# Height transform on row sums and differences, weights queued behind x, modes mixed by halves

## The edit

Rows h and h+128 are first added and subtracted on chip: VectorE makes the sums and GpSimd the differences (the last difference is VectorE's). The even frequencies are projected from the sums, the odd ones from the differences, each in one matmul of 32 output rows in place of two accumulated ones of 64; their number stays. The 8 weight chunks move to SyncE's queue behind the last x group, and the first 5 loads for the convolution behind them. The weights are laid out by halves of the output channels: chunks 0 to 3 make half 0, chunks 4 to 7 half 1. Each mixing fill now evicts 128 x 512, ScalarE issues the stores (4 per chunk, 24 partitions x 8 runs of 512 bytes each) and, between fills, the loads of half 0; half 0 becomes rows inside `modes`, half 1 at the start of `images`, after the first convolution's x part.

```diff
-    WEIGHTS_AT = {-6: (0,), -4: (1,), -3: (2, 3), -2: (4, 5, 6), -1: (7,)}
+    WEIGHT_PLACES = (4, 5, 0, 1, 2, 3, 6, 7)
...
+def load_kept(queue, t, mixed_dram, b, h, ys):
+
+    for y in ys:
+        got = mixed_dram[h, y, b].rearrange("p q j y o -> (p q) j y o")[0:2 * NX, :, y]
+        (to_q, size), (to_j, tiles), (to_o, run) = got.ap
+        both = bass.AP(tensor=got.tensor, offset=got.offset,
+                       ap=[[to_q, size], [to_j, tiles], [to_q * NX, 2], [to_o, run]])
+        queue.dma_start(t["kept"][HALF * h:HALF * h + HALF, :, :, y], both).then_inc(t["kept_in"][h], 16)
...
+def rows_of_half(pe, t, put, h, i):
+
+    half = slice(HALF * h, HALF * h + HALF)
+    for o in range(ROWS_O):
+        for q in range(BANKS):
+            rows_q = t["inv_h"][half, :].rearrange("p (f u q e) -> p q u e f", f=2, q=BANKS, e=2)
+            mm = pe.matmul(put[NY * q:NY * q + NY].rearrange("p (n o) -> p n o", o=ROWS_O)[:, :, o],
+                           t["kept"][half, :, :, :, ROWS_O * i + o].rearrange("p j r a -> p (j r a)"),
+                           rows_q[:, q], start=True, stop=True)
+    return mm
...
+        def fold(engine, g, u, s):
+
+            engine.wait_ge(x_in[g % BUFS], 16 * (g // BUFS) + 16)
+            if g >= 2:
+
+                engine.wait_ge(h_done, 2 * (g - 2) + u + 1)
+            last = s == 1 and g + 1 == groups and u == 1
+            engine.tensor_tensor(folded[:, g % 2, s, u], xin[:, g % BUFS, 0, u], xin[:, g % BUFS, 1, u],
+                                 ALU.subtract if s else ALU.add
+                                 ).then_inc(last_difference if last else differences_made if s else sums_made, 1)
...
# SyncE
+            for k, place in enumerate(WEIGHT_PLACES):
+                if place < BUFS:
+                    folded_groups(sp, groups - BUFS + place + 1)
+                elif k > BUFS:
+                    sp.wait_ge(h_done, 2 * groups)
+                sp.dma_start(wts[k].rearrange("p q y o -> p (q y o)"), a["mode_w"][k]).then_inc(w_in[k], 16)
+            sp.wait_ge(w_in[chunks - 1], 16)
             for i in range(X_EARLY):
                 sp.dma_start(t["xin"][:, i].rearrange("p f q -> p (f q)"), a["x_conv"][0, i]
                              ).then_inc(t["x_in"][i], 16)
+            sp.wait_ge(modes_stored[1], 16 * TILES * FIRST_HALF)
+            load_kept(sp, t, mixed_dram, 0, 1, (0, 1))
...
# TensorE, along_h
-                    for j in range(2):
-                        for s in range(2):
-                            c0 = 4 * u + 2 * j
-                            mm = pe.matmul(psum[NPP * j:NPP * j + NPP, 2 * n + u, :], fwd_h[:, s, :],
-                                           xin[:, g % BUFS, c0:c0 + 2, W * s:W * s + W],
-                                           start=(s == 0), stop=(s == 1))
+                    for s in range(2):
...
+                        for j in range(2):
+                            at = NPP * (2 * j + s)
+                            mm = pe.matmul(psum[at:at + NPP, 2 * n + u, :], fwd_h[:, s, :],
+                                           folded[:, n, s, u, 2 * W * j:2 * W * j + 2 * W], start=True, stop=True)
...
# TensorE, mixing
+            for m in range(FILLS):
+                k, part = divmod(m, 2)
+                if part == 0:
                     pe.wait_ge(w_in[k], 16)
+                if m >= SLOTS:
+
+                    pe.wait_ge(mode_copied, m - SLOTS + 1)
+                for e in range(PER_BANK):
...
+            pe.wait_ge(t["kept_in"][0], 16 * YS)
+            for i in range(SPEC_UNITS):
+                rows_of_half(pe, t, psum[:, SLOTS + i, :], 0, i).then_inc(rows_made, 1)
...
# ScalarE
+            for m in range(FILLS):
+                act.wait_ge(mode_done, m + 1)
+                put = mixed[m // 2][:, PER_BANK * (m % 2):PER_BANK * (m % 2) + PER_BANK].rearrange("p q m -> p (q m)")
+                act.activation(put, psum[:, m % SLOTS, :], ACT.Copy).then_inc(mode_copied, 1)
+                if m % 2 == 1:
+                    act.wait_ge(mode_copied, m + 1)
+                    for j in range(TILES):
+                        store_modes(act, m // 2, j)
+                if m == FILLS // 2 + 1:
+                    act.wait_ge(modes_stored[0], 16 * TILES * FIRST_HALF)
+                    load_kept(act, t, mixed_dram, 0, 0, range(YS))
+            act.wait_ge(modes_stored[1], 16 * TILES * FIRST_HALF)
+            load_kept(act, t, mixed_dram, 0, 1, (2, 3))
...
# TensorE, images
-            for kind, i, slot in ahead:
-                conv_or_rows(0, kind, i, slot)
+            convolve_x(0, 0)
+            pe.wait_ge(kept_in[1], KEPT_LOADS * 16)
+            for i in range(SPEC_UNITS):
+                rows_of_half(pe, k, psum[:, SLOTS + i, :], 1, i).then_inc(rows_made, 1)
+            pe.wait_ge(rows_copied, SPEC_UNITS)
+            convolve_modes(0, 0)
+            convolve_x(0, PAIR)
+            convolve_modes(0, PAIR)
```

More of the change, by code:

```diff
@@ L22 @@
 NX = NY = 2 * MODES
-NP, NPP = 2 * MODES + 1, 64
+PARITY = MODES + 1
+NPP = 32
 TILES = 4
@@ L61, in schedule @@
 def schedule():
-    ahead = [("rows", k, k % SLOTS) for k in range(SPEC_UNITS)] + [("conv", k, k % SLOTS) for k in range(CONV_AHEAD)]
+    ahead = [("conv", k, k % SLOTS) for k in range(CONV_AHEAD)]
     order = [("conv", k, k % SLOTS) for k in range(CONV_AHEAD, ROW_UNITS)] + [("group", 0, 0)]
@@ L96, in uses_of_slots, with rows_to_sbuf @@
     return uses
[L99 to L110, removed]
+def load_kept(queue, t, mixed_dram, b, h, ys):
[14 more added lines that the diff above has]
+    return mm
+def rows_to_sbuf(t, h, i):
+    return t["spec_rows"].rearrange("p n (h u o) -> p u h n o", h=2, o=ROWS_O)[:, i, h]
 def modes(nc, psum, a, t, mixed_dram, batch):
@@ L116, in modes @@
     BUFS = 4
-    XS = 4
+    XS = 8
     groups = batch * C // GROUP
     per_image = C // GROUP
-    chunks = NX // XS
+    chunks = 2 * NX // XS
     PRODUCTS = 3
[L122 to L127, removed]
-    WEIGHTS_AT = {-6: (0,), -4: (1,), -3: (2, 3), -2: (4, 5, 6), -1: (7,)}
+    ROWS_OUT = YS * batch * PRODUCTS
+    ON_CHIP = HALF_O * YS
+    PER_BANK = 4
+    FILLS = 2 * NX // PER_BANK
+    FIRST_HALF = chunks // 2
+    WEIGHT_PLACES = (4, 5, 0, 1, 2, 3, 6, 7)
+    SLOTS_OF_K = [PARITY * (k % 2) + k // 2 for k in range(MODES + 1)]
+    SLOTS_OF_K += [PARITY * (k % 2) + (MODES + k) // 2 for k in range(1, MODES + 1)]
     K_BANKS = ((0, 16, 6), (16, 32, 7), (32, 33, 4))
@@ L136, in sem @@
             return ctx.enter_context(nc.semaphore(name))
-        xin = t["image"][:, 0:HL * W // 2].rearrange("p (n c q) -> p n c q", n=BUFS, c=GROUP)
-        chunk_places = t["image"].rearrange("p (n q y o) -> p n q y o", n=chunks, q=XS, o=C)
-        wts = [chunk_places[:, (k + chunks // 2) % chunks] for k in range(chunks)]
+        xin = t["image"][:, 0:HL * W // 2].rearrange("p (n s u q) -> p n s u q", n=BUFS, s=2, u=2)
+        folded = t["image"][:, 3 * HL * W // 4:].rearrange("p (n s u q) -> p n s u q", n=2, s=2, u=2)
+        chunk_places = t["image"].rearrange("p (n q y o) -> p n q y o", n=chunks, q=XS, o=HALF_O)
+        wts = [chunk_places[:, place] for place in WEIGHT_PLACES]
         fwd_h, fwd_w = sb("fwd_h", [P, 2, NPP]), sb("fwd_w", [P, 2, NY])
@@ L163, in modes @@
         mode_done, mode_copied = sem("mode_done"), sem("mode_copied")
-        modes_stored = sem("modes_stored")
+        modes_stored = [sem(f"modes_stored{h}") for h in range(2)]
+        rows_made, rows_copied = sem("rows_made"), sem("rows_copied")
         block = ctx.enter_context(nc.Block())
@@ L182, in store_modes, with folded_groups @@
         def store_modes(queue, n, j):
-            queue.dma_start(mixed_dram[STORED * n:STORED * n + STORED, j].rearrange("q m e -> m q e"),
-                            mixed[n][NY * j:NY * j + ROWS_OUT]).then_inc(modes_stored, 16)
+            h, k = divmod(n, FIRST_HALF)
+            put = mixed_dram[h].rearrange("y b p q j v o -> (y b p) q j (v o)")[:, XS * k:XS * k + XS, j]
+            queue.dma_start(put, mixed[n][NY * j:NY * j + ROWS_OUT]).then_inc(modes_stored[h], 16)
+        def folded_groups(engine, n):
+            engine.wait_ge(sums_made, 2 * n)
+            engine.wait_ge(differences_made, 2 * n - (n == groups))
+            if n == groups:
+                engine.wait_ge(last_difference, 1)
+        def fold(engine, g, u, s):
[6 more added lines that the diff above has]
+                                 ).then_inc(last_difference if last else differences_made if s else sums_made, 1)
         @block.sync
@@ L193, in _ @@
                 if g >= BUFS:
[L195 to L204, removed]
+                    folded_groups(sp, g + 1 - BUFS)
+                sp.dma_start(xin[:, g % BUFS].rearrange("p s u q -> p (s u q)"), x_g[g]).then_inc(x_in[g % BUFS], 16)
+            for k, place in enumerate(WEIGHT_PLACES):
[5 more added lines that the diff above has]
+            sp.wait_ge(w_in[chunks - 1], 16)
             for i in range(X_EARLY):
```

(47 more changed lines are left out.)

75 lines of the change are left out of this document (41 added, 34 removed).

## The computation

```python
def _fno_layer(x, w1, w2, conv_w, conv_b, gn_w, gn_b):       # MX = MY = 16
    x_ft = jnp.fft.rfft2(x, axes=(-2, -1))
    top = jnp.einsum('bixy,ioxy->boxy', x_ft[:, :, :MX, :MY], w1)
    bot = jnp.einsum('bixy,ioxy->boxy', x_ft[:, :, H - MX:, :MY], w2)
    out_ft = zeros; out_ft[:, :, :MX, :MY] = top; out_ft[:, :, H - MX:, :MY] = bot
    x_spec = jnp.fft.irfft2(out_ft, s=(H, W), axes=(-2, -1))
    x_loc = jnp.einsum('oi,bixy->boxy', conv_w, x) + conv_b[None, :, None, None]
    h = jax.nn.gelu(x_spec + x_loc + x, approximate=False)
    ...                                    # group norm over pairs of channels

def _L1_conv_ref(x, ...):                  # second layer
    f = fwht(fwht(x, axis=-1), axis=-2)
    f = jnp.einsum('oc,bchw->bohw', Wq, f)
    f = jnp.sign(f) * jnp.maximum(jnp.abs(f) - T, 0.0)
    y = ifwht(ifwht(f, axis=-1), axis=-2)
    return y + x
```

## Baseline

| what | value |
|---|---|
| time, median of 3 runs | 931.72 us (914.09 to 937.59) |
| profiled execution's own time | 914.09 us |
| its span, slowest core (core 6) | 912.1 us |
| spans of the 8 cores | 881.8 to 912.1 us |
| median span and granted clock, die 0 / die 1 | 886.0 us, 0.945 / 898.1 us, 0.931 |
| busy, PE / DVE / ACT / POOL | 791.5 / 534.7 / 545.9 / 307.7 us |
| first slices of the span (22.8 us each), POOL busy | 0 up to about 340 us |
| VectorE add or subtract of 128 x 1024 (L912), mean | 1217 ns |
| GpSimd add or subtract of 128 x 512 (L521), mean | 1273 ns |
| mode weights on ScalarE's queue | 8 loads of 2048 KB |

### Profiler output for the unedited kernel

One profiled execution on the slowest core, in us unless ns is written; L12 is line 12 of the kernel. 1 busy time (PEld: TensorE's weight loads), 2 busy tenths in 40 slices (PEclk: granted clock), 3 DMA queues, 4 the chain that ended last, 5 costly groups with the idle time before them and its releaser, 6 DMA issues.

```text
span 912.1 us, 19574 instructions; the slowest of 8 cores (881.8 to 912.1 us)
## 1 busy us (share of the span) xinstructions
PE 791.5 (87%) x8340; PEld 658.3 (72%) x8340; DVE 534.7 (59%) x758; ACT 545.9 (60%) x693; POOL 307.7 (34%) x196
## 2 busy tenths in 40 slices
PE   2878866359969989999999999896996999999996
PEld 0335335333359988999999996236995999999995
DVE  0222211017846656667878875774774887887884
ACT  0111213316778726667887875568964788787782
POOL 0000000000000005666787784000002778778774
PEclk9998977759978878888999999997997999999999
DMA  8999999558937610454555656984670355556555
GB/s 261 334 332 316 319 334 337 128 177 275 304 151 300 284 52 3 139 167 147 191 189 185 192 179 182 332 274 183 279 297 26 104 152 184 163 162 184 163 164 161
DMA packets 93493, 189.42 MB, mean 208 GB/s; under 512 B 10848, under 2 KB 79072, under 8 KB 88288
## 3 DMA queue, kind: packets, MB, share of 16 engines
q1 hardware_dynamic: 89096, 170.22, 56.3%
q10 hardware_dynamic: 4312, 17.96, 6.0%
HBM read 119.47 MB, written 68.68 MB: 206 GB/s over the span
## 4 chain that ended last, share of the span: by engine, by line
PE 72%; DMA 17%; ACT 4%; DVE 3%; issue 3%; SPq 0%; ACTq 0%; DVEq 0%
PE psum L688 13%; PE psum L713 13%; PE psum L704 13%; PE psum L679 9%; DMA image<-x_modes 9%; PE psum L695 7%; PE psum L629 5%; PE psum L222 3%; PE psum L639 3%; DMA gathered<-x_conv 3%; DMA normed<-image 3%; ACT image L725 2%; PE psum L278 2%; PE psum L253 2%; PE psum L614 2%
## 5 line engine op out<-in xcount | busy, mean ns | idle before, releaser
L822 POOL TENSOR_TENSOR soft<-soft,sign 128x1024 f32<-128x1024 f32 x64 | 147.2, 2300 | 587.9 <-ACT soft L802 587.9
L521 POOL TENSOR_TENSOR freq<-soft 128x512 f32<-128x512 f32 x128 | 160.3, 1273 | 5.0
L688 PEld LDWEIGHTS psum<-wht_full,gathered 128*128 128x128 f32 x1024 | 131.9, 202 | 11.7 <-issue 6.0
L688 PE MATMUL psum<-wht_full,gathered 128*128 128x128 f32 x1024 | 132.6, 286 | 5.7 <-ACT gathered L741 5.7
L679 PE MATMUL psum<-mix,image 128*128 128x128 f32 x1024 | 130.5, 297 | 6.4 <-ACT image L725 5.1
L713 PE MATMUL psum<-wht_full,along_h 128*128 128x128 f32 x1024 | 130.2, 283 | 6.7 <-DVE along_h L941 6.5
L679 PEld LDWEIGHTS psum<-mix,image 128*128 128x128 f32 x1024 | 129.6, 213 | 7.0 <-issue 5.2
L713 PEld LDWEIGHTS psum<-wht_full,along_h 128*128 128x128 f32 x1024 | 124.1, 198 | 8.7 <-issue 8.7
L704 PE MATMUL psum<-wht_full,freq 128*128 128x128 f32 x1024 | 128.7, 281 | 0.3
L704 PEld LDWEIGHTS psum<-wht_full,freq 128*128 128x128 f32 x1024 | 123.0, 197 | 0.7 <-issue 0.6
L906 DVE TENSOR_TENSOR soft<-psum,thr 128x1024 f32<-128x1024 f32 x64 | 78.4, 1225 | 69.0 <-ACT psum L794 69.0
(11 more groups left out here) (67 smaller groups left out, 822.3 us busy)
## 6 DMA issues: line engine op xcount, KB each, us to landing
image<-x_modes SPq DMA_DIRECT2D x16, 2048.0 KB, 21.4
resid<-normed SPq DMA_DIRECT2D x126, 256.0 KB, 3.1
y<-resid SPq DMA_DIRECT2D x63, 512.0 KB, 3.3
normed<-image SPq DMA_DIRECT2D x12, 2048.0 KB, 6.8
xin<-x_conv SPq DMA_DIRECT2D x40, 512.0 KB, 8.3
image<-mode_w ACTq DMA_DIRECT2D x8, 2048.0 KB, 27.2
gathered<-x_conv SPq DMA_DIRECT2D x8, 512.0 KB, 9.2
sign<-x_conv SPq DMA_DIRECT2D x8, 512.0 KB, 8.8
```

The costliest lines, as they stand in the source:

```text
L521: engine.tensor_tensor(freq[:, i % 2, s], part[:, :, 0], part[:, :, 1], op).then_inc(freq_made, 1)
L688: mm = pe.matmul(psum[:, bank + o, at:at + P], gathered[:, o, t, f], k["wht_full"][:, :], start=True, stop=True)
L822: pool.tensor_tensor(part, part, sign[:, i % 2, :], ALU.mult).then_inc(soft_made, 1)
```

## Forecast, written ahead of the run

DMA was taken to bound the kernel up to about 157 us. Gains of 8 us in rows' work, about 2 in the convolution and a couple in evictions made about 12 us less: 916 us, between 884 and 928.

## Measured

The edit cost 3.3% of the run time.

The changed kernel took 947.97 us (median of 12 runs, 935.62 to 949.84), beside 936.62 us for the kernel before on the same chips (14 runs, 912.63 to 998.45). The medians differ by 11.4 us, 1.2%. Over the runs of each kernel in which neither die of the chip lagged behind the other the ratio is 1.033, with a 95% interval of 1.019 to 1.047: slower, though the interval leaves open whether by more than 2%.

A forecast was written before the change was run, and what follows sets the result against it.

The forecast's parts named there:

- the forecast's sum: Whole kernel: 8 us of rows' work, about 2 of convolution, a couple of evictions; about 12 us less, 1.3%.
- the folding is hidden: Input stage: a 2 MB group arrives in 6.5 us, against VectorE sums of 2.4 and GpSimd differences of about 5.
- The last x group was to land near 108 us: Input stage: x groups without weights beside them land near 108 instead of 126 us; mixing begins near 133 instead of 149.
- The mixing was to take about 39 us: Mixing on ScalarE: about 4 us a chunk, 32 in all, plus some 7 for half 0; ends near 171.
- ScalarE behind queued weights: Mixing: the slower case, ScalarE stuck on stores behind queued weights, adds at most 10 us; slower overall had chance 0.06.
- Half of the rows' work was to be left behind the mixing: Between mixing and convolution: half the work of turning modes into rows, formerly 185 to 202 us, is gained, 8 us.
- Behind the first convolution nothing was to change: Rest of the kernel: no change; the convolution stays near the DMA's rate, the second layer is TensorE's.

The follow-up runs named there:

- second run of the changed kernel: The changed kernel again, nothing edited, beside the kernel before on the same chip: 957.30 us (8 runs) beside 942.47 (17 runs).

## Review

### Why the forecast failed

The forecast was 916 us, about 12 less; the kernel became slower: 948.0 against 936.6 us in the first measurement, 957.3 against 942.5 in the second. **The main cause: adding and subtracting the rows stops the stream of x between the two images and holds up the last projections (132.8 us instead of 118.8 without it), and ScalarE, which issues 32 stores and half 0's loads between its evictions, stretches the mixing of the modes from 21 to 38 us. The first convolution starts 10.0 us later (213.9 against 203.9).** With both undone it starts at 201.3 us and the kernel takes 941.0 us beside 942.5, a ratio of 0.9996 (0.994 to 1.006). The stretched mixing was in the forecast's sum; the folding was not. The forecast had the mixing begin at 133 us and the convolution, by its gain of 12 us, near 192; they began at 153.2 and 213.9. So 20 of the 22 us between forecast and measured start were there when the mixing began.

- The step that failed: the folding is hidden, since 2.4 us of VectorE and 5 us of GpSimd per group are less than the 6.5 us in which the DMA brings a group. For the first image it was hidden, but barely: up to 85 us the DMA stayed full (0.99, 336 GB/s) while GpSimd was busy for 69 of 70 us. The durations were taken from rows where the two engines did not read two SBUF operands each at the same time. Here a GpSimd difference took 3.34 us beside VectorE's sums and 2.34 us where VectorE stood still, and a VectorE sum 2.4 us in the mean, 1.22 alone. Two differences are then 6.7 us a group, more than 6.5, so no slack was left for a stop.
- The stop was overlooked. At the end of the first image VectorE makes its modes ahead of the next sum, TensorE waits for the sum, and GpSimd for TensorE. Beside GpSimd the modes took 8.5 us instead of 4.5, GpSimd stood still for 10 to 13 us, and from 95 to 100 us the DMA moved 20 GB/s on core 6. Between 85 and 110 us the DMA's median share fell from 0.92 to 0.67. The last x load was issued at 106.9 us instead of the 99.6 without folding, and the other 7 of the 14 us that the folding costs came behind it, where each group still waits for its additions. With all additions on VectorE each took 1.22 us, the modes 4.6 us, and the last projection came at 126.2 us.
- The Trainium skill (SBUF — State Buffer, "Who interferes with whom") says that a VectorE instruction with two SBUF inputs contends with a GpSimd instruction that reads SBUF, and calls the pair of ports that they share an exclusive lock. By that rule a sum and a difference follow each other. The trace agrees nearly: 1.22 and 2.34 make 3.56, and 3.34 was measured. In the second layer VectorE's additions have one input in PSUM, and a GpSimd operation of the same size takes 2.31 us there.
- The last x group was to land near 108 us and the mixing to begin near 133, since the x groups no longer share the DMA with weights. This fell short even without folding: the projections ended at 118.8 us and the mixing began at 140.3. The new order of the queue alone gives 12 us (130.6 to 118.8, and 151.8 to 140.3 for the mixing), not 16. The last x load is issued no earlier for it (99.6 against 99.8 us).
- The mixing was to take about 39 us, by 4 us a chunk on ScalarE and 7 for half 0's round. Right: 38.0. With the stores issued by SyncE and half 0's loads behind the last eviction it took 22.3. The make-up was uneven: four issues took 1.8 to 6.5 us, and 12.5 us in the kernel without folding, where they fell further into the weight stream. The forecast had named ScalarE behind queued weights as the way to a slower kernel, with 10 us at most.
- Half of the rows' work was to be left behind the mixing. From the end of the mixing to the convolution it took 22.7 us against 33.8, 11 less, while the mixing ended 21 us later, which leaves the 10. But these 11 us are not all gained: half 0's round, for which TensorE waited 10.95 us, now lies inside the mixing. With the stores on SyncE, where it lies behind, the distance was 30.1 us, and with the folding undone as well 35.1.
- Behind the first convolution nothing was to change. At full clock that held: 682 us from there to the end, before and after. Core pairs with about the same clock are 6 to 14 us longer in the changed kernel, as its start is 10 later. The measured 3.3% is more than the start explains: its reference is two executions of the kernel before at 912.6 and 916.9 us. In the one execution near them with a trace, at 914.1 us, the slowest core was held at 0.81 of the clock in one image; by its clocks every one of the first 12 runs of the changed kernel had a core with two such stretches. Whether the change makes them likelier is not settled: 42% and 84% of its core pairs had two in two measurements, against 76% for the kernel before.
- The sum itself was off by 4 us: 12 less than the 931.7 us of the runs before is 920, not 916.

Open: with one of the two costs undone the convolution starts only 1.9 and 2.2 us after that of the kernel before, yet the medians are 8 us above it (949.6 and 949.3 against 941.4). Sorted by clock, the core pairs of the kernel without folding took 888.0, 914.5 and 939.3 us with none, one and two stretches of 0.81, against 884.4, 909.8 and 933.6 of the kernel before beside it. So 4 to 6 us remain at the same clock, 2 to 4 of them without a cause; one core at full clock does not show them (883.2 us with a start at 202.2, which leaves 681.0).

### What to carry to other kernels

Take the duration of a VectorE or GpSimd operation from a row where the other engine does what it will do beside it; work split between them can take longer than on VectorE alone. An engine that is busy for 69 of 70 us can still be hidden behind the DMA, but it can't make up for a stop: look for the place where the stages change, not only at the price of a group. Don't put DMA issues between the evictions of an engine on which TensorE waits, least of all while large loads fill the queues: four small stores held ScalarE for up to 12.5 us. A load order that frees an early stage gains only what the chain behind it, here the round through DRAM, can use.

### What the runs showed of the hardware

- The issue of a DMA is not a fixed price. Four stores of 96 KB in runs of 512 bytes took 1.8 us to issue where the DMA was 61 to 83% busy. While 2 MB loads filled it (96% and more) the same four took from 2.1 to 12.46 us on ScalarE and 16.57 us on SyncE, and a single issue up to 11.3 us.
- An addition of 128 x 1024 from SBUF alone took VectorE 1.22 us and GpSimd 2.34 us when the other stood still, and up to 3.38 and 3.40 us beside each other.
- TensorE's granted clock had a level of 0.81 in stretches of some 150 us, once or twice in an execution, mostly together on two neighbouring cores: in the changed kernel's profile cores 0 and 1 had it in both images, 2 and 3 in none, 4 and 5 in the second. In the second run of the changed kernel the convolution stage of the first image took 48 to 49 us on cores 0 to 3, at clocks of 0.94 to 0.97, and 53 to 56 us on cores 4 to 7, at 0.76 to 0.82.
- The Trainium skill (TensorE: Matmul & The Clock Gate, "Seeing it yourself") describes a peak-current limiter that holds a whole die at 13/16 of full clock, 81%. The level agrees with the 0.81 of the trace. The extent doesn't: from 375 to 400 us and from 725 to 750 us of the changed kernel's profile, cores 0 and 1 were at 0.81 and cores 2 and 3 of the same die at 1.00, all four in the same dense stage. The measurement decides for this kernel.
